# Expert weight copies all on VectorE, behind the SwiGLU product, and one table read per turn on ScalarE

**Profile.** One profiled execution on the slowest core, in us unless ns is written; L12 is line 12 of the kernel. 1 busy time (PEld: TensorE's weight loads), 2 busy tenths in 40 slices (PEclk: granted clock), 3 DMA queues, 4 the chain that ended last, 5 costly groups with the idle time before them and its releaser, 6 DMA issues.

```text
span 915.4 us, 18199 instructions
## 1 busy us (share of the span) xinstructions
PE 687.7 (75%) x4346; PEld 565.7 (62%) x4346; DVE 668.4 (73%) x1796; ACT 401.0 (44%) x1115; POOL 632.0 (69%) x516
## 2 busy tenths in 40 slices
PE   1335454507878878967878788799999999999996
PEld 1224352206767777857768687567777676777774
DVE  5889899923555555645546556499989999999995
ACT  2768683304566656745566657422112122111210
POOL 0277777777777777168888888888887888888200
PEclk9999999857999998979999999899999999999998
DMA  8622345415656665457767777533233343323200
GB/s 294 252 93 108 129 158 180 151 59 157 201 175 204 203 191 171 159 133 169 156 140 175 174 165 169 129 49 61 72 60 70 68 88 64 61 69 57 40 26 24
DMA packets 121751, 116.82 MB, mean 128 GB/s; under 512 B 16400, under 2 KB 104944, under 8 KB 121584
## 3 DMA queue, kind: packets, MB, share of 16 engines
q1 hardware_dynamic: 79728, 78.62, 27.8%
q0 software_dynamic: 41984, 37.78, 19.7%
HBM read 59.52 MB, written 56.82 MB: 127 GB/s over the span
## 4 chain that ended last, share of the span: by engine, by line
POOL 42%; PE 17%; issue 16%; DVE 12%; ACTq 5%; DMA 2%; ACT 2%; SPq 2%; DVEq 1%; POOLq 0%
POOL xres L449 25%; POOL expert_rows L424 14%; ACTq L248 4%; DVE xr L1232 3%; POOL W L445 3%; DVE xr L1239 3%; PE ob L739 3%; PE ob L827 2%; PE kvb L730 2%; PE bank L730 2%; PE bank L791 1%; PE bank L785 1%; PE bank L802 1%; DMA xin<-expert_rows 1%; PE ob L814 1%
## 5 line engine op out<-in xcount | busy, mean ns | idle before, releaser
L449 POOL DMA_INDIRECT xres<-expert_out,gidx x192 | 309.1, 1610 | 83.7 <-issue 57.9
L424 POOL DMA_INDIRECT expert_rows<-xr,sidx x256 | 251.2, 981 | 118.4 <-issue 80.9
L1163 DVE TENSOR_SCALAR lin<-bank 128x256 f32<-128x256 f32 x160 | 68.0, 425 | 126.8 <-PE bank L730 107.8
L719 PE MATMUL bank<-cst,xin 128*128 128x128 f32 x320 | 69.1, 300 | 80.8 <-issue 38.2
L739 PE MATMUL ob<-wslot,hid 128*128 128x128 f32 x640 | 109.6, 296 | 20.3 <-DVE hid L1171 18.3
L544 ACT ACTIVATE xT<-bank 128x256 f32<-128x256 f32 x160 | 63.6, 397 | 123.6 <-issue 64.7
L1155 DVE COPY wslot<-W 128x384 f32 x240 | 85.0, 382 | 39.2 <-PE ob L739 34.5
L730 PE MATMUL kvb<-xT,wslot 128*128 128x128 f32 x640 | 107.5, 294 | 1.9 <-ACT wslot L538 0.6
L739 PEld LDWEIGHTS ob<-wslot,hid 128*128 128x128 f32 x640 | 87.8, 199 | 33.7 <-DVE hid L1171 32.8
L730 PE MATMUL bank<-xT,wslot 128*128 128x128 f32 x640 | 103.2, 286 | 0.0
L805 PE MATMUL bank<-xr,cst 128*128 128x512 f32 x192 | 98.7, 610 | 3.7 <-DVE xr L1215 3.7
(11 more groups left out here) (164 smaller groups left out, 1285.7 us busy)
## 6 DMA issues: line engine op xcount, KB each, us to landing
xin<-expert_rows SPq DMA_DIRECT2D x320, 80.0 KB
expert_out<-yo SPq DMA_DIRECT2D x20, 512.0 KB
expert_out<-goh SPq DMA_DIRECT2D x20, 512.0 KB
W<-weights SPq DMA_DIRECT2D x1, 6144.0 KB, 18.7
expert_rows<-zeros SPq DMA_DIRECT2D x66, 80.0 KB, 17.9
spill<-xc SPq DMA_DIRECT2D x16, 320.0 KB, 2.2
expert_rows<-xr,sidx POOLq DMA_INDIRECT x256, 2.3
xc<-spill SPq DMA_DIRECT2D x16, 256.0 KB, 3.1
```

The source lines that it names most:

```text
L424: pool.indirect_dma_start(out=xs[g][:, :], out_offset=bass.IndirectOffsetOnAxis(ap=sidx[:, n:n + 1], axis=0), in_=row(s * TPS + t, 0, ROW) ...
L449: pool.indirect_dma_start(out=xres[:, (s * TPS + t) * E:(s * TPS + t + 1) * E], out_offset=None, in_=yd[g][:, :], in_offset=where, compute ...
L719: m = pe.transpose(XTB[q % 2][:, h * P:(h + 1) * P], xin[q][:, h * ROW:h * ROW + E], ident)
L1163: TS(lin[u][:], LNB[u][:, 0:2 * FT], 1.0 - LIMIT, 1.0 + LIMIT, ALU.max, ALU.min).then_inc(lin_ready, 1)
```

**Starting point.**

| what | before |
|---|---|
| time, median of 3 | 919.03 us |
| the profiled execution's own time | 917.32 us |
| its span | 915.4 us |
| TensorE (PE) busy | 687.7 us, 75% |
| VectorE (DVE) busy | 668.4 us, 73% |
| GpSimd (POOL) busy | 632.0 us, 69% |
| ScalarE (ACT) busy | 401.0 us, 44% |
| between 275 and 325 us of the span: PE, DVE, ACT busy | 42.15, 28.24, 29.82 us |
| weight copy on DVE (line 1155) | 240 times, mean 382 ns |
| clip (1163), product (1171), SiLU (550) | 160 times each, means 425, 417, 402 ns |

**Task.**

```python
vals, idx = jax.lax.top_k(gf, K)            # 4 of 32 experts per token
w = jax.nn.softmax(vals, axis=-1)
h1 = jnp.einsum('th,efh->tef', tf, w1) + b1
glu = jnp.minimum(h[..., ::2], LIMIT)
lin = jnp.clip(h[..., 1::2], -LIMIT, LIMIT)
h = glu * jax.nn.sigmoid(ALPHA * glu) * (lin + 1.0)
out = jnp.einsum('tef,ehf->th', h * combine[:, :, None], w2) + combine @ b2
```

**Patch.** ScalarE made the weight copy of the second block of every odd tile, and read a table of its own for it, with every fourth entry (`seconds`). Now VectorE makes all copies, and ScalarE reads only the contiguous table of 16 entries. The semaphore of ScalarE's copies is gone. On VectorE the product of the tile before (`hidden`) now stands ahead of the copies in each step.

```diff
@@ ScalarE
-            def weights_in(n, q, e):
-
-                act.wait_ge(y_done, since(n, BUFS - 1))
-                act.activation(wslot[q % BUFS][:, WROW:], W[:, ds(e * WROW, WROW)], ACT.Copy).then_inc(w2nd_ready, 1)
-
...
-            def seconds(n, count):
-
-                return table(etab[0:1, ds(n * 2 + 3, 4 * count - 3, 4)], mybir.EngineType.Activation, NE - 1)
-
...
                 out = experts(n, BODY)
-                second = seconds(n + 2 * AHEAD, BODY // 2 - (AHEAD // 2 if last else 0))
...
-                    if q % 2 and (not last or q < BODY - AHEAD):
-                        weights_in(n + (q + AHEAD), q + AHEAD, second[q // 2])
...
-                weights_in(g * NT + 1, 1, seconds(g * NT + AHEAD, 1)[0])
@@ TensorE
-            def up(n, q, second):
+            def up(n, q):
                 pe.wait_ge(xT_ready, ready(n))
                 pe.wait_ge(w_ready, n + 1)
-                if q % 2:
-                    pe.wait_ge(w2nd_ready, second)
@@ VectorE
                 at = table(etab[0:1, ds(n * 2, 2 * count)], mybir.EngineType.DVE, NE - 1)
-                return [at[2 * i:2 * i + (1 if i % 2 else 2)] for i in range(count)]
+                return [at[2 * i:2 * i + 2] for i in range(count)]
...
                     up(n + q, q)
+                    if not first or q:
+                        hidden(n + (q - 1), (q - 1) % BODY)
                     if not last or q < BODY - AHEAD:
                         weights_in(n + (q + AHEAD), q + AHEAD, at[q])
-                    if not first or q:
-                        hidden(n + (q - 1), (q - 1) % BODY)
```

More of the change, by code:

```diff
@@ L208, in build @@
         xs_loaded = [sem(f"xs_loaded{q}") for q in range(BODY)]
-        ft_done, xT_ready, w_ready, w2nd_ready, g_done, l_done = sems("ft_done xT_ready w_ready w2nd_ready g_done l_done")
+        ft_done, xT_ready, w_ready, g_done, l_done = sems("ft_done xT_ready w_ready g_done l_done")
         lin_ready, silu_ready = sems("lin_ready silu_ready")
@@ L748, in tiles @@
                         turn(n + (q + AHEAD), (q + AHEAD) % BODY, i * 32 + 32 * (g * BODIES + (q + AHEAD) // BODY + 1))
-                    up(n + q, q, i * (BODY // 2) + (g * NT + q + 1) // 2)
+                    up(n + q, q)
                     if not first or q >= AHEAD:
```

**Forecast.** The prediction took ScalarE, with its two register reads a turn, to set the pace where the change acts. It summed 22 + 29 = 51 us, so 919 becomes 868 us, with 854 to 884 us in 8 of 10 cases.

**After the run.** Run time went down by 5.4%.

| | before | after |
|---|---|---|
| time, median of 4 | 919.18 us | 870.0 us |
| range of the runs | 918.37 to 921.89 us | 866.58 to 873.03 us |
| span of the profiled execution | 915.4 us | 864.8 us |
| TensorE (PE) busy | 687.7 us | 651.8 us |
| VectorE (DVE) busy | 668.4 us | 676.5 us |

The ratio after to before is 0.9459, with a 95% interval of 0.9419 to 0.9499. The length of a turn is read from SyncE's loads of rows (line 339): from 452.67 to 543.78 us are five turns before, from 438.80 to 497.24 us four turns after.

A forecast was written before the change was run, and what follows sets the result against it.

The forecast's parts named there:

- the prediction's first step: At ScalarE's turn of eight expert tiles, the 2.98 us register read was taken to be the strided table, which goes.
- TensorE no longer runs dry between turns: Between turns of eight expert tiles, TensorE was to stop running out of work once the strided read goes.
- The product ahead of the copies: In VectorE's step, the earlier product should give the down projection its operand earlier; nothing was counted for that.
- ScalarE's loss of four copies a turn: In the expert tiles, ScalarE was to lose four copies a turn to VectorE, about 0.38 us each there.
- The second group's ten turns: In the second group of expert tiles, ten turns were to gain 2.9 us each, 29 us.
- The first group, forecast at 22 us: Second group's start moves by about 22 us and no more, as GpSimd must first scatter all the first group's rows.
- Attention starts earlier and passes the gain on: Behind the tiles, VectorE is busy nine tenths or more to the end, so attention just starts earlier, keeping the gain.
- GpSimd's last gathers have some 40 us to spare: GpSimd's gathers start 24 us earlier, the last with some 40 us to spare, so they shouldn't bind.

**Why the prediction was right, and where its sizes were off.**

**The main cause.** The kernel became 49 us faster mainly because ScalarE no longer reads a register table with every fourth entry at each turn of eight tiles. In the chain of waits of the kernel before, that read took 2.98 us, beside 1.27 us for a contiguous one of 16 entries, and ScalarE stood still for 4.19 us. With the strided read put back and used, and all else as changed, the kernel took 912.7 us; with four neighbouring entries read in its place it took 881.4 us; and the kernel before with that read folded into one contiguous read, copies and order untouched, took 879.6 us. So the prediction's first step, that the 2.98 us were the strided read, is shown; when it was made it was only inferred from the order of two reads and from VectorE's shorter stop. Of the 42.7 us that the strided read costs, 31.3 us are the stride, and 11.4 us are there for a second read of any kind, with the small copy that used its value.

**"TensorE no longer runs dry between turns."** Only half right. It no longer runs dry for ScalarE, but still waits once a turn for the first rows (1.49 us in the stretch looked at; 13.0 us in 9 waits between 210 and 350 us). In the chain of waits of the kernel after, SyncE first reads its own table for 2.02 us and the rows then take 2.04 us to land. Such waits for rows were in the kernel before too, 5.5 us in 6. The clock tells of the old stop: between 308 and 310 us, behind two idle pieces of TensorE of 0.89 and 1.39 us, the granted clock was 0.50 in the kernel before, and between 304 and 316 us it stays at 1.00 in the kernel after:

```profile
308.00:310.00 2.00, 2.00 (x11) 1.95 (x11) 0.43 (x1) 2.00 (x8) 1.40 (x2) 0.50 0.31 101
```

(This row of the kernel before gives the stretch, its length, the busy time of PE, PEld, DVE, ACT and POOL with the number of instructions, the granted clock, the DMA share and GB/s.) Four matmuls of the up projection took 1.08 us there, and 0.61 us where the clock was 1.00. The Trainium skill, page "TensorE: Matmul & The Clock Gate", section "What's actually happening", names two levels, 1.2 and 2.4 GHz; by that rule 0.50 is the lower one, and the trace agrees.

**The product ahead of the copies, counted as nothing.** This is the term that was mis-sized. With the product behind the copies again and nothing else changed, the kernel took 881.4 us, so the place is worth 11.4 us: a turn of 15.74 us in place of 14.61 us. The copy has to wait 0.38 us for its slot, and the product stood behind that wait without need of it. The place is worth that much only once the strided read is gone: with the read put back, the new place and the moved copies together gave 6.4 us. The prediction also let ScalarE's loss of four copies a turn help. Moving the copies brought nothing that can be seen: 879.6 us with the copies on ScalarE and one read of 24 entries, 881.4 us with all copies on VectorE in the old order and a read of 16. What the 8 entries more cost the first of the two was not measured by itself.

**The second group's ten turns, forecast at 2.9 us each, 29 us.** It gained 32.7 us. From its first loads to those of the next turn it took 19.3 us in both kernels; the eight turns behind that gave 30.5 us, and the last with its stores 2.3 us. Later in the group a turn fell from 18.22 to 14.61 us, by 3.6 us. Without the strided read and with the product in its old place a turn was 15.74 us, so the read's end gave 2.5 us, less than the forecast 2.9, and the product's place 1.1 us.

**The first group, forecast at 22 us.** The forecast took ten turns to be worth more than could be had, as the second group may start only when GpSimd has scattered all its rows. That limit was the right one: the first group's last store was issued 31.1 us earlier, yet the second group's loads started only 19.5 us earlier, behind the last scatter at 371.36 us. That scatter was 2.3 us later than in the kernel before, which the 22 us did not foresee.

**Attention starts earlier and passes the gain on.** Right, within 2 us: it took 335.3 us from the last store to the end, and 333.6 us before.

**GpSimd's last gathers have some 40 us to spare.** They did not bind, but little is left. VectorE adds the last gather of sequence 14, the last but one of the 16, to its result. Before, GpSimd was through with that gather at 846.8 us and the addition began at 883.62 us, 37 us later; after, it is 826.3 and 832.52 us:

```profile
824.75 1.54 POOL L449 DMA_INDIRECT xres<-expert_out,gidx  x1 [0.30 <-issue]
```

```profile
832.52 0.68 DVE L1264 TENSOR_TENSOR xres<-xres,W 128x512 f32<-128x512 f32 x1
```

The gathers could start only 22.9 us earlier, as the scatters are ahead of them, and attention moved by over 50 us. Of the 6.2 us that are left, the landing of the data takes a part, which the trace does not give for gathers; for scatters it is 2.3 us. An estimate from these rows: of a further gain in the second group 4 to 6 us would reach the end, and then GpSimd would bind. This was not run.

**The forecast of 868 us.** 870.0 us were measured. That the two lie so close is in part luck, as errors cancel. With the product in its old place the kernel took 881.4 us, 38.8 us less than the kernel before beside it, and not 51: the second group then gained 20.6 us in place of 29, and the first moved the second's start by 17.1 us in place of 22, as its own last store (at 374.99 us) and not the scatter was the limit. The product's place, counted as nothing, made up for that.

**What to carry to other kernels.**

Busy shares don't show what an engine spends in reading registers. Look for idle time put down to "issue" that recurs once a turn, and at the queue's own entries in the chain of waits; lay the entries that one engine needs side by side, and read them in one go. In an engine that works in order, put what the next engine waits for ahead of what has to wait itself. And before counting a gain twice, look for the thing that it can't pass: here the scatters that were still running between the groups.

**What the runs showed of the hardware.**

The length of a register read from SBUF went with the stride of its entries more than with their number. On ScalarE, 4 entries at every fourth address took 2.77 to 3.23 us in the 36 reads of the kernel before and of the one with that read put back; 4 neighbours, read at the same place, 0.91 to 1.12 us in 18 reads; 16 neighbours 1.02 to 2.19 us in the 20 reads of the kernel after, with a median of 1.09 us; 20 or 24 neighbours, all with one read, 1.49 to 1.99 us. At a stride the number counts too: where the last turn of a group needs only 3 strided entries, the read took 1.94 to 2.02 us. The 4 neighbours that ScalarE reads when a group's loop has ended took only 0.31 to 0.54 us; whether the quieter moment or their even first entry makes them shorter than the 0.91 to 1.12 us, no run shows. The shortest read of a table in these traces, of one entry, was 278 ns. The Trainium skill, page "DMA: Bandwidth & Descriptors", section "Latency and other measured facts", gives about 600 ns as the floor of a `tensor_load`; here the measurement decides, and it is less than half of that. Why the strided one is slow, whether each entry is fetched by itself, no run here shows.
